# Working a four-layer quantised adapter stack in units of 128 tokens with all features, with V's two parts in one stationary operand and u inside the next W1 product

### What is the reference?

```python
def reference(x, thresholds, deltas, zero_points, ids_a, ids_b, W1, W2, lora_A, lora_B, A3, B3):
    # layer 0: 8 thresholds; every element is quantised with the step and zero point of its group
    gi = sum(abs(x)[..., None] <= thresholds, axis=-1); idx = minimum(gi, 7)
    d, zp = deltas[idx], zero_points[idx]
    q = (clip(round(x / d) + zp, 0, 63) - zp) * d
    x = x + where(gi == 8, 0, q)
    # layer 1: a full 1024 x 1024 weight, chosen for each batch
    x = x + einsum('bsi,boi->bso', x, W1[ids_a])
    # layer 2: a common weight and an adapter of rank 32, chosen for each batch
    x = x + x @ W2.T + 0.5 * (x @ lora_A[ids_b]) @ lora_B.T
    # layer 3: an adapter of rank 16, chosen for each batch
    x = x + (x @ B3[ids_a].T) @ A3[ids_a].T
```

### Which lines change?

A unit is now 128 tokens with all 1024 features, two units a batch, so a tile of the quantiser keeps its 128x1024 elements. W1's product runs unit by unit with 128 moving columns, followed by the W2 product of the same unit. V is loaded once in float32 and split on the chip for each batch into `v_hl`: rounded part in columns 0 to 63, remainder in 64 to 127 of one stationary operand, contiguous for each feature tile, so V takes two matmuls a feature tile. u is loaded in float32 and split for each batch too; its four pairs of matmuls run after the third output tile of the next batch's W1 product. Slots are counted through the whole run and no longer by batch, and the program of VectorE and ScalarE has no loop. Only E and G are stored to DRAM at the start.

```diff
...
+        v_hl = sb("v_hl", [P, KT, P], f32r)
+        low_hc = sb("low_hc", [P, T], f32r)
...
-        x2_bank = [pb(f"x2_bank{i}") for i in range(PAIRS)]
+
+        x2_bank = [pb(f"x2_bank{i}") for i in range(BANKS)]
         acc = [pb(f"acc{i}") for i in range(ACCS)]
-        low_bank = x2_bank[0]
+        low_bank = x2_bank[2]
...
             def load_v(a, lab):
-                for tile, la_from, g_from in ((vh, lah_dram, gh_dram), (vl, lal_dram, gl_dram)):
-                    for r in (0, DUP):
-                        sp.dma_start(tile[:, r:r + R2, :].bitcast(f32).rearrange("p r k -> p (r k)"),
-                                     la_from[bass.ds(lab, 1)].rearrange("a p n -> (a p) n")).then_inc(v_in, 16)
-                        sp.dma_start(tile[:, r + R2:r + R, :].bitcast(f32),
-                                     g_from[bass.ds(a, 1)].rearrange("a p r k -> (a p) r k")).then_inc(v_in, 16)
+                sp.dma_start(va[:, :, :], la[bass.ds(lab, 1)].rearrange("a p k r -> (a p) k r")) \
+                    .then_inc(v_in, 16)
+                sp.dma_start(vg[:, :, :], g_dram[bass.ds(a, 1)].rearrange("a p k r -> (a p) k r")) \
+                    .then_inc(v_in, 16)
 
             def ids_of(b):
                 a = sp.value_load(ids_a[0:1, bass.ds(b, 1)], min_val=0, max_val=NA - 1)
@@ -212,6 +198,7 @@
                 return a, lab
...
+            def during(b, first, second):
+
                 a, lab = ids_of(b + 1)
+                if not first:
+                    store(b - 1, 0)
+                    store(b - 1, 1)
+                sp.wait_ge(vl_ready, 2 * (b + 1))
+                load_v(a, lab)
+                sp.wait_ge(x1_ready, UN * b + 2)
+                load_x(b + 1, 1)
                 for j in range(PAIRS):
-                    sp.wait_ge(pair_done, PAIRS * b + j + 1)
+                    sp.wait_ge(w1_used, PAIRS * b + j + 1)
                     load_w1(a, j)
-                if ahead:
-                    sp.wait_ge(x1_ready, 2 * (b + 1) + 1)
+                    if j == 0:
+                        sp.wait_ge(ul_ready, b + 1)
...
+            def w1_diagonal(b, j):
+                pool.wait_ge(w1_in[j], 16 * (b + 1))
+                diag = w1b[:, 2 * j:2 * j + 2, 0:P]
+                nc.gpsimd.tensor_tensor(diag, diag, eye[:, :].unsqueeze(1).to_broadcast([P, 2, P]), ALU.add) \
+                    .then_inc(w1_ready, 1)
...
-        ACT_LA, DVE_LA = 3, 4
-        ACT_A3, DVE_A3, DVE_D = 4, 5, 5
-        ACT_G, DVE_G = 10, 11
-        ACT_E, DVE_E = (12, 12, 13, 13), (13, 13, 14, 14)
-        ACT_W2, DVE_W2 = (9, 10, 12, 13, 15, 16, 18, 19), (10, 11, 13, 14, 16, 17, 19, 20)
-
-
-        FIRST, SECOND, THIRD, LATER = range(4)
-        X2_AT = ((4, 5, 6, 7), (5, 6, 7, 8), (6, 7, 8, 9), (7, 8, 9, 9))
-        ACT_LOW, DVE_LOW = (9, 10, 11, 12), (10, 11, 12, 13)
-        ACT_OUT = (2, 3, 4, 5)
+                for j in range(PAIRS):
+                    w1_diagonal(b, j)
+
+
+        DVE_D, ACT_G = 5, 9
+        ACT_E = (15, 15, 16, 16)
+        ACT_W2, DVE_W2 = 9, 10
+
+        X2_AT = (13, 15)
+
+        ACT_V, DVE_V = 14, 15
+        ACT_U, DVE_U = 19, 21
+        ACT_LOW, DVE_LOW = 26, 27
+        ACT_OUT = (30, 30, 31, 32)
+        END = STEPS + PER + 1
...
+            def round_v(b):
+                act.wait_ge(v_in, 32 * (b + 1))
+                if b:
+                    act.wait_ge(low_done, b)
+                else:
+                    act.wait_ge(pads, 3)
+                nc.scalar.activation(v_hl[:, :, 0:R2], va[:, :, :], ACT.Copy).then_inc(vh_ready, 1)
+                nc.scalar.activation(v_hl[:, :, R2:R], vg[:, :, :], ACT.Copy).then_inc(vh_ready, 1)
+
+            def round_u(b, part):
+                act.wait_ge(u_in, 64 * (b + 1))
+                if b:
+                    act.wait_ge(acc_done, ACCS * b)
+                if part == 0:
+                    nc.scalar.activation(u_hh[:, :], ua[:, :], ACT.Copy).then_inc(uh_ready, 1)
+                else:
+                    nc.scalar.activation(u_hl[0:DUP, :], ua[0:DUP, :], ACT.Copy).then_inc(uh_ready, 1)
...
-                if s == DVE_A3:
-                    dve.wait_ge(a3h_ready, 1)
-                    nc.vector.tensor_tensor(a3l, a3s, a3h.bitcast(f32), ALU.subtract).then_inc(a3l_ready, 1)
...
+                ends_unit = n % G == 1 and G < n < STEPS + G
+                if ends_unit:
+                    await_selection(n - 2)
+                if n < STEPS:
+                    value(n)
+                if not ends_unit and 2 <= n < STEPS + 2:
+                    await_selection(n - 2)
+                if not ends_unit and 1 <= n < STEPS + 1:
+                    clamp(n - 1)
+                for i in range(2):
+                    c, off = divmod(n - X2_AT[i], G)
+                    if off == 0 and 0 <= c < UN * B:
+                        split_x2(c, i)
+                if 2 <= n < STEPS + 2:
+                    select(n - 2)
+                if ends_unit:
+                    close_unit(n // G - 1)
...
-            def w1_x1(b, c):
-                pe.wait_ge(x1_ready, 2 * b + c + 1)
-                for o in range(OT):
-                    j = o // 2
-                    if c == 0 and o % 2 == 0:
-                        pe.wait_ge(w1_ready, OT * b + 2 * (j + 1))
-                    for k in range(c * HALF, (c + 1) * HALF):
-                        last = nc.tensor.matmul(x2_bank[j][:, (o % 2) * T:(o % 2 + 1) * T],
-                                                w1b[:, o, k * P:(k + 1) * P], x1[:, k, :],
-                                                start=(o % 2 == 0 and k == 0), stop=(k == KT - 1),
+                                     a3s[:, cols], start=False, stop=True).then_inc(e_done, 1)
+
+            def w1_x1(b, t, tiles):
+
+                for o in tiles:
+                    if t == 0 and o % 2 == 0:
+                        pe.wait_ge(w1_ready, PAIRS * b + o // 2 + 1)
+                    i = o // HALF
+                    for k in range(KT):
+                        at = (k - o) % KT * P
+                        last = nc.tensor.matmul(x2_bank[2 * t + i][:, o % HALF * P:(o % HALF + 1) * P],
+                                                w1b[:, o, at:at + P], x1[:, t, k, :],
+                                                start=(o % HALF == 0 and k == 0), stop=(k == KT - 1),
                                                 skip_group_check=True)
-                    if c == 1 and o % 2 == 1:
-                        last.then_inc(pair_done, 1)
+                    if t == 0 and o % HALF == HALF - 1:
+                        last.then_inc(bank0_done, 1)
+                    if t == 1 and o % 2 == 1:
+                        last.then_inc(w1_used, 1)
 
             def v_x2(tiles):
 
                 for k in tiles:
-                    for i, (v, xs) in enumerate(((vh, x2h), (vl, x2h), (vh, x2l))):
-                        last = nc.tensor.matmul(low_bank[:, 0:T], v[:, :, k], xs[:, k, :],
-                                                start=(k == 0 and i == 0), stop=(k == KT - 1 and i == 2),
+                    for xs in (x2h, x2l):
+                        last = nc.tensor.matmul(low_bank[:, 0:T], v_hl[:, k, :], xs[:, :, k, :],
+                                                start=(k == 0 and xs is x2h), stop=(k == KT - 1 and xs is x2l),
                                                 skip_group_check=True)
                 if tiles[-1] == KT - 1:
                     last.then_inc(low_done, 1)
 
-            def product(q, k):
-                t, h = divmod(q, 2)
-                cols = slice(h * DH, (h + 1) * DH)
-                for i, (xs, w) in enumerate(((x2h, w2h), (x2h, w2l), (x2l, w2h))):
-                    nc.tensor.matmul(acc[q][:, :], xs[:, k, t * P:(t + 1) * P], w[:, k, cols],
-                                     start=(k == 0 and i == 0), stop=False, skip_group_check=True)
-
-            def u_low(q):
+            def product(t, k, halves=(0, 1)):
+                for xs, w in ((x2h, w2h), (x2h, w2l), (x2l, w2h)):
+                    for h in halves:
+                        nc.tensor.matmul(acc[2 * t + h][:, :], xs[:, t, k, :], w[:, k, h * DH:(h + 1) * DH],
+                                         start=(k == 0 and xs is x2h and w is w2h), stop=False, skip_group_check=True)
+
+            def u_low(b, q):
                 t, h = divmod(q, 2)
                 cols = slice(h * DH, (h + 1) * DH)
                 cut = slice(t * P, (t + 1) * P)
-                nc.tensor.matmul(acc[q][:, :], lows[:, cut], uhh[:, cols], start=False, stop=False,
+                if q == 0:
+                    pe.wait_ge(ul_ready, b + 1)
+                    pe.wait_ge(lowl_ready, b + 1)
+                nc.tensor.matmul(acc[q][:, :], low_hc[:, cut], u_hh[:, cols], start=False, stop=False,
                                  skip_group_check=True)
-                nc.tensor.matmul(acc[q][:, :], lows[:, cut], ul0[:, cols], start=False, stop=True,
```

(282 more changed lines are left out.)

402 lines of the change are left out of this document (129 added, 273 removed).

### What did one profiled run look like?

The page is one execution under the profiler, slowest core; times in us unless marked ns, Lnnn a source line. Parts: engine busy times, 40 slices in busy tenths (PEclk is TensorE's granted clock), DMA queues, the critical chain, the costliest instruction groups (busy, mean ns, idle before and its releaser), DMA issues.

```text
span 523.9 us, 6604 instructions
## 1 busy us (share of the span) xinstructions
PE 489.1 (93%) x2224; PEld 422.9 (81%) x2224; DVE 408.9 (78%) x464; ACT 336.7 (64%) x354; POOL 72.3 (14%) x79
## 2 busy tenths in 40 slices
PE   2976738999999999999999999999999999999997
PEld 2954627888898889888898889888988889888985
DVE  4989998989897998899898969897889959820100
ACT  6983868497667878598559847785668845800101
POOL 2034103200031004300140005000420014000000
PEclk9997969899999999999999999999999999999999
DMA  8997857130573058405552428213740544230002
GB/s 287 408 421 254 299 164 257 69 100 2 165 321 101 0 165 280 140 2 165 170 191 60 143 101 282 60 44 121 260 148 13 165 163 158 61 125 0 0 0 80
DMA packets 28414, 77.85 MB, mean 149 GB/s; under 512 B 3696, under 2 KB 15472, under 8 KB 24304
## 3 DMA queue, kind: packets, MB, share of 16 engines
q1 hardware_dynamic: 28400, 77.69, 43.6%
HBM read 63.78 MB, written 13.89 MB: 148 GB/s over the span
## 4 chain that ended last, share of the span: by engine, by line
PE 82%; SPq 6%; DMA 4%; DVE 3%; issue 3%; ACT 2%; POOL 0%; DVEq 0%; POOLq 0%; ACTq 0%
PE x_bank L690 37%; PE acc L711 34%; PE x_bank L701 9%; DMA stage<-w2t 2%; DMA a3l_dram<-x 2%; PE acc L720 1%; PE acc L718 1%; SPq L244 1%; SPq L211 1%; DVE y L496 1%; SPq L210 1%; ACT tq L361 1%; ACT mask L376 1%; SPq L206 1%; SPq L219 1%
## 5 line engine op out<-in xcount | busy, mean ns | idle before, releaser
L690 PE MATMUL x_bank<-x,w1b 128*128 128x256 f32 x1024 | 224.0, 381 | 11.8 <-DVE x L506 11.8
L690 PEld LDWEIGHTS x_bank<-x,w1b 128*128 128x128 f32 x1024 | 195.4, 191 | 39.7 <-DVE x L506 12.2
L361 ACT ACTIVATE tq<-xin,magic,rdelta 128x1024 f32<-128x1024 f32 x128 | 157.0, 1234 | 3.0 <-DMA xin<-x 3.0
L496 DVE COPY_PREDICATED y<-mask,uq 128x1024 f32<-128x1024 int16 x112 | 151.7, 1355 | 0.1
L376 ACT ACTIVATE mask<-absx,negtop 128x1024 bf16<-128x1024 f32 x112 | 127.9, 1142 | 6.9 <-DVE y L496 5.8
L475 DVE TENSOR_SCALAR tq<-tq,par 128x1024 f32<-128x1024 f32 x128 | 99.2, 775 | 12.6 <-ACT tq L361 8.2
L329 POOL TENSOR_TENSOR w1b<-w1b,eye 128x128 f32<-128x128 f32 x64 | 63.7, 1015 | 315.8 <-DMA w1b<-w 315.8
L711 PE MATMUL acc<-w2h,x2l 128*128 128x512 f32 x256 | 100.2, 391 | 0.0
L711 PE MATMUL acc<-w2l,x2h 128*128 128x512 f32 x256 | 100.1, 391 | 0.0
L711 PE MATMUL acc<-w2h,x2h 128*128 128x512 f32 x256 | 100.0, 391 | 0.0
L484 DVE TENSOR_SCALAR uq<-tq,ylow,yhigh 128x1024 f32<-128x1024 f32 x112 | 93.1, 831 | 6.1 <-ACT mask L376 3.8
(11 more groups left out here) (50 smaller groups left out, 269.2 us busy)
## 6 DMA issues: line engine op xcount, KB each, us to landing
w1b<-w SPq DMA_DIRECT2D x32, 1024.0 KB, 4.8
xin<-x SPq DMA_DIRECT2D x16, 512.0 KB, 4.3
out<-outb SPq DMA_DIRECT2D x14, 512.0 KB, 3.7
w1b<-w2n SPq DMA_DIRECT2D x4, 1024.0 KB, 13.3
stage<-w2t SPq DMA_DIRECT2D x8, 512.0 KB, 5.7
vh<-lah_dram SPq DMA_DIRECT2D x16, 128.0 KB, 2.1
vl<-lal_dram SPq DMA_DIRECT2D x16, 128.0 KB, 2.2
uhh<-eh_dram SPq DMA_DIRECT2D x16, 128.0 KB, 4.2
```

Source lines behind the costliest of these rows:

```text
L361: nc.scalar.activation(tq[:, s % TQ, :], chunk(xin, c), ACT.Identity, bias=magic[:, 0:1], scale=rdelta[:, g:g + 1]).then_inc(t_ready, 1)
L496: nc.vector.copy_predicated(y[:, :], mask[:, s % MK, :].bitcast(i16), uq[:, s % 2, :]) \
L690: last = nc.tensor.matmul(x2_bank[j][:, (o % 2) * T:(o % 2 + 1) * T], w1b[:, o, k * P:(k + 1) * P], x1[:, k, :], start=(o % 2 == 0 and k = ...
```

### How long did it take before?

| | before |
|---|---|
| time, median of 3 runs | 524.66 us |
| the profiled execution's own time / its span | 525.86 us / 523.9 us |
| PE (TensorE matmul) busy | 489.1 us, 93% |
| DVE (VectorE) busy | 408.9 us, 78% |
| ACT (ScalarE) busy | 336.7 us, 64% |
| POOL (GpSimd) busy | 72.3 us, 14% |
| matmul instructions | 2224 |
| chain that ended last | PE 82%, DMA issue by SyncE 6%, DMA 4%, DVE 3% |
| instructions of the chain: W1 (L690) / W2 (L711) / V (L701) | 37% / 34% / 9% |

### Faster or slower?

Faster: a run takes 6.7% less time than it did.

The changed kernel takes 489.55 us (median of 4 runs, 488.44 to 490.88) against 524.87 us before (4 runs, 524.42 to 525.40): a ratio of 0.933, 95% interval 0.930 to 0.935.

A forecast was written before the change was run, and what follows sets the result against it. TensorE was taken to bound the kernel from 122 us on, VectorE's pace the start. 524.7 - 20 (seven shorter periods) - 17 (start) + 4 (waits) + 1 (batch 0's u) gave about 492 us; predicted 491 us, range 477 to 507.

The forecast's parts named there:

- V: V product in each batch: contiguous operand, 16 instructions at 112 ns, from 5.6 us to 1.8 us, 3.8 us less.
- W1 with 128 moving columns: W1 product in each batch: 256 instructions at 112 ns each take 28.6 us, 1.0 us more a batch.
- W2 and u: W2 and u in each batch: they keep their 104 instructions at about 228 ns.
- The wait between x2's split and the next x1: Steady batches: x1 ready 12 us after x2's split, W2 covers 11 us; 0.5 us a batch, 4 us in all.
- The start: Before the second batch: VectorE, relieved of splits, sets the pace; W1 begins at 105 instead of 122 us, 17 us less.
- the first u: Batch 0's u: adds 1 us to the total.

### Why was the prediction right in its total, and where one step was not?

The prediction was 491 us (its terms add up to 492.7 us), and 489.55 us were measured. The main cause of the gain is that the stationary operand of V, the thin product of both adapters' down projections, became contiguous, so that its weight loads take 188 instead of 338 ns; that it carries both parts of V adds a smaller share. The second cause is that half of W2's product of the first batch moved into time in which TensorE had waited for x1, the quantised input of the next W1 product. A unit below is 128 tokens, half a batch.

**V: right.** It was forecast to fall from 5.6 us to 1.8 us a batch, since a contiguous operand should run at the rate of the small matmuls at the start of the kernel, 112 ns. It fell to 1.86 us, 116 ns each. That this rate fitted was partly luck: those matmuls move 128 columns of float32, V moves 256 rounded columns, and W1's float32 matmuls with 256 columns take 216 ns. The rounded matmuls of W2 were the better measure, 228 ns for 512 columns. Its weight loads went from 338 to 188 ns and the spacing of its matmuls from 233 to 116 ns. The cause was shown in both directions. With the contiguous layout alone, the old kernel took 505.4 us instead of 525.2 us; with the strided layout back, the changed kernel took 504.8 us instead of 489.6 us. Having 16 matmuls instead of 24 is the smaller part, 8 x 116 ns = 0.9 us a batch of 3.7 us. By the traces V gives 7 x 3.74 us after the second batch's start and 4.2 us before it (6.04 to 1.87 us), 30 us in all. The spans differ by 34.8 us, and W1 and the waits of the steady part cost some 12 us against it (7 x 1.76 us).

**W1 with 128 moving columns: right.** It was forecast to cost 1.0 us more a batch, from 18 matmul instructions of the same shape at the start of the kernel, 112 ns each. It cost 1.24 us (28.87 against 27.63 us), 113 ns each. Twice the instructions cost 4% more time, and each moves half of the columns.

**W2 and u: right.** They were forecast unchanged and take 23.7 us a batch in both.

**The wait between x2's split and the next x1: right.** The forecast was that the next x1 is ready some 12 us after the last x2 split, while one W2 product covers about 11 us, and 0.5 us a batch was allowed. In the batch from 182.80 us on x1 was ready 10.0 us after the split, the split ended 1.3 us after W2's product of 10.9 us had begun, and TensorE waited 0.52 us, at the second unit. Together the steady period came to 54.93 us; forecast were 54.1 us and the 0.5 us.

**The start: the size near, the step wrong.** The prediction said that the second batch would begin 17 us earlier because "VectorE no longer splits lora_A, A3, G and E, and nothing waits for their stores; its pace then sets the time". The second batch began 22.2 us earlier, and the reason was another. The second part's x1, which VectorE's pace sets, came only 1.6 us earlier: of the about 6.5 us that VectorE was relieved of, 4.6 us went to work that now stands ahead of that point, two more splits of W2's weights, the split of V and two of x2's splits. VectorE's wait of 2.3 us for a store went away as forecast, but its waits for ScalarE up to that point grew from 4.3 to 6.1 us. For the second batch's own x1 VectorE's pace gave 5.5 us (ready at 99.2 instead of 104.7 us), but TensorE reached that batch only 0.8 us later, so it was TensorE's own work that set the start. About 7 us of VectorE work put back at the start delayed the second unit by 3.65 us in the trace and the kernel by 7.6 us in the median, so the relief was worth something, but its net was small. What shortened the start was the order on TensorE. From the moment it could take up the second half of the first batch's W1 product, TensorE needed 47.9 us to the second batch before (74.21 to 122.13 us) and 27.4 us after (72.60 to 99.95 us). Of the 20.6 us of difference, 10.9 us are the W2 product of the first unit, which ran during the wait for x1; 4.2 us are V; 1.9 us are u, moved into the next batch; and some 3.6 us are a W1 part that ran at a lower clock, a wait for x2's split and a slower W2 start. When the W2 product of the first unit was put behind the second unit's W1 product, in the first batch alone, the second batch began 13.1 us later and the kernel took 503.4 us: 10.9 us for the matmuls and 2.7 us because TensorE, idle for 12.8 us, restarted at half the clock.

The prediction never counted this overlap, although the change's order of the first batch shows it. That its total held so closely was luck: its too small gain at the start (17 for 22 us) met a too large one later. It took 20 us less 4 us for waits and 1 us for the first u, 15 us, and 12.6 us were measured, as W1 cost 1.7 us more than forecast over seven batches and the first batch's u 1.85 us instead of 1.

What is not shown is how the two causes add up. Undoing the layout cost 15.3 us and undoing the order of the first batch 13.8 us, each alone; no run undid both, and none isolates the smaller units or the move of u.

### What carries over to other kernels?

Compare the weight load's duration from line to line: one that is far above the others (338 against 188 ns) can mark a strided stationary operand, and its layout may be worth more than the count of matmuls. Compare at the same granted clock: W1's contiguous loads took 333 ns each in the changed kernel while the clock was at 0.50 (36 to 40 us), and 192 ns at 1.00. In a pipelined kernel, count for the first pass what TensorE can do before each thing it waits for; work units that close earlier let it do half of the next product in time that is otherwise idle, and that gain comes once. Look also how far the next operand is behind: here only 0.8 us more could have been gained in that way before x1 would have been late. The price of smaller moving tiles can be read from matmuls of the same shape and type that the kernel already runs, as here for W1.

### What was not expected of the hardware?

A weight load's recorded duration is not its cost in the stream: loads of 192 ns and matmuls of 277 ns follow each other every 113 ns in W1. In V the spacing was 116 ns with loads of 188 ns and 233 ns with loads of 338 ns. And idle time on TensorE can cost more than itself, by the clock behind it, and here not in proportion to its length. With the first unit's W2 product put behind the second unit's W1 product in the first batch, that W1 product came after 12.8 us of idle time and took 17.24 us. In the changed kernel the first unit's came after 5.0 us and took 17.21 us, with the clock at 0.50 of full speed from 35 to 41 us, and the second unit's came after 1.95 us and took 14.56 us at full clock. With the VectorE work added at the start, 3.27 us of idle time ahead of the second unit cost nothing more either: 14.56 us.
